# Other due times in the plan of the second loop: the batch behind stops while the batch ahead takes its maxima, and goes on beside its exponentials

## The chip, the cores and the metric

One core of a Trainium2 chip runs the whole program. The metric is the device time of one execution in microseconds; the kernel before was timed in three runs and one further execution was profiled. PE is TensorE, DVE VectorE, ACT ScalarE, POOL GpSimd and SP SyncE; PEld is PE's weight load.

## The reference

The reference is an audio tower of four layers on x of 4 x 750 x 64: a dilated convolution, and then four attention or state space blocks, each with a feed forward block behind it. The change touches the stretch of the first feed forward block and the second attention block. Cut to what matters there:

```
sx  = x @ hl_w + hl_b                           # four heads of 16
for each of 4 experts e, 4 heads n:             # a causal attention each
    o[e,n] = softmax(q[e,n] k[n]^T + mask) v[n] # 743 tokens
gate = softmax(o @ gate_w + gate_b) over e
f   = layernorm(sum_e gate[e] o[e] + sx); f = layernorm(f + fc2(relu(fc1(f))))
h   = h + f * softmax(f @ fgate_w)              # end of the block
y   = layernorm(layernorm(h)); xm = y @ Wx      # L1 attention, linear in the tokens
ks  = softmax over tokens(xm @ Wk); qs = softmax over 4(xm @ Wq)
a   = y + attention of ks, qs, xm; h = h + a + W2 gelu(W1 layernorm(a))
```

## The kernel before

The program has four loops over the four batches. Tokens lie in six tiles of 124 (744 columns, in two chunks of 372). The second loop is the one that changes.

A batch goes through the second loop in two halves. The half called f0 is the attention of the four experts and has three stages. In stacking (`pe_stack`, `act_stack`, `dve_stack`) the keys and the queries of four experts are projected, split into three bf16 parts and stacked: five stacks of four pieces, where the pieces 0, 2 and 3 share one PSUM buffer that ACT has to copy out (L870) before PE writes the next. In the scores (`attend_pe`, L932 to L939) PE makes score tiles of 2 heads, in 72 steps, into three PSUM buffers, with four spare 128 x 128 matmuls a step in turns 1 to 3 (L816, L939), and DVE takes the row maxima (L1042). The maxima are turned, ACT moves them (L1015), and SP copies them by DMA into the query tiles (L1008). In the exponentials PE makes the scores again, transposed (L980, L983), in two PSUM buffers; ACT takes 72 exponentials (L1029), two per group; PE multiplies a group's probabilities with the values (L997), and DVE copies an output out eight times (L1067). A group is one expert, one chunk of queries and one tile of keys: nine an expert, 36 in all, counted here from 0; "25a" is the first half of group 25.

The other half, m0 and then a1, turns the outputs back, gates and adds them, runs fc1 and fc2 with two norms by head (m0), and then the whole second attention block with its Gelu layer (a1). Almost every step of it waits for another engine.

There are five turns. Turn t runs f0 of batch t ("ahead") together with m0 and a1 of batch t - 1 ("behind"); turn 0 has no batch behind, and turn 4 has only that. `woven` merges the two programs for each engine when the kernel is built: each program yields a due time before each piece, `front` and `back` stretch these times, and the piece with the lowest due time comes next, so that every engine's queue is one fixed order. In its own time f0 stacks up to 43.5, takes scores to 93.5, and exponentials from 100.5 to 156.3; m0 runs from 0 to 48, a1 from 49 to 93.2. In turns 0 and 4 the times stay as they are (`natural`). PE's pieces of the batch behind get 0.6 more (`back_pe`).

ACT's table loads aren't written in the program: one is put ahead of every function that isn't in the table at hand. m0 and a1 want, in this order, Exp, Sqrt, Sqrt, Exp, Sqrt, Exp, Exp, Sqrt and Gelu (twice); Identity and Relu want none. f0 wants Exp only.

Of the kernel before, what the change touches and what calls it, by code (L numbers as in the profile page):

```python
# [141 lines left out]
def audio_tower(nc, x, pack, selectors, w2s, ups, out):  # L142
    ctx = ExitStack()
    with ctx:
# [2352 lines left out]


        def front(t):
            return 1.15 * t if t < 43.5 else 50 + 1.5 * (t - 43.5) if t < 93 else 124.25 + 1.05 * (t - 93)  # L2500

        def back(t):
            return 1.28 * t

        def back_pe(t):
            return back(t) + 0.6
# [29 lines left out]
        def _(pe):  # L2536
# [12 lines left out]
            for turn in range(TURNS):  # L2549
                at, alone = (natural if turn == 0 else front), turn == 0  # L2550
                to, last = (natural if turn == NIT else back_pe), turn == NIT
                turn_of(turn, f0_pe(pe, at, alone, 0 if alone else 4),
                        chain(m0_pe(pe, to, last), a1_pe(pe, to, last)))
                part_over(pe, 1, (0.8,), turn, TURNS)
# [13 lines left out]
        @block.scalar  # L2568
        def _(act):
            act.wait_ge(first_in, 16)  # L2570
            act.activation(nA0[:, :], P("a0_Alog"), ACT.Exp)
            act.activation(nA3[:, 0, :], P("a3f_Alog"), ACT.Exp)
            act.activation(nA3[:, 1, :], P("a3b_Alog"), ACT.Exp)
            act.drain().then_inc(S("A_exp"), 1)
            act.wait_ge(consts_ready, 1)
            batch[0] = 0
            conv_act(act)
            for it in batches():
                act.wait_ge(weights_in, 16 * (WCH - 1))
                scan0_act(act)  # L2580
                sx_act(act)
                part_over(act, 0)
            for turn in range(TURNS):
                at, to = (natural if turn == 0 else front), (natural if turn == NIT else back)
                turn_of(turn, f0_act(act, at), chain(m0_act(act, to), a1_act(act, to)))
                part_over(act, 1, None, turn, TURNS)
            for it in batches():
                ffn1_act(act)
                attn2_act(act)
                ffn2_act(act)  # L2590
                part_over(act, 2, None, it, TURNS)
            part_over(act, 2, None, NIT, TURNS)
            for it in batches():
                scan3_act(act)
                ffn3_act(act)
                part_over(act, 3)

        @block.vector
        def _(dve):
# [19 lines left out]
            for turn in range(TURNS):  # L2619
                at, to = (natural if turn == 0 else front), (natural if turn == NIT else back)  # L2620
                turn_of(turn, f0_dve(dve, at), chain(m0_dve(dve, to), a1_dve(dve, to)))
                part_over(dve, 1, None, turn, TURNS)
# [316 lines left out]
```

## Time and profile before

| | us |
|---|---|
| median of three runs | 3240.95 |
| lowest and highest | 3229.89, 3244.07 |
| profiled execution, time | 3234.46 |
| profiled execution, span | 3232.6 |

The span is the time from the first to the last instruction of the profiled execution; its time has 1.9 us more around it. The mean granted clock of TensorE is 0.876 of full speed, which is a mix of its two levels, 1.2 and 2.4 GHz. Times in the trace are counted from the start of the span. Turn 0 of the second loop ends at about 518 us, and turns 1, 2 and 3 begin at about 518, 747 and 978; turn 4 ends at 1309.

### The profile page before, as it was taken

Reading aid. Unit: us, or ns where it says so; the run is one execution under the profiler, and the core shown is the slowest. Engines: PE = TensorE matmul, PEld = TensorE weight load, DVE = VectorE, ACT = ScalarE, POOL = GpSimd, SP = SyncE. Lnnn points to the kernel's source line nnn. Section 1 sums busy time; section 2 is a strip of 40 time slices with the busy share of each in tenths; the row PEclk is TensorE's granted clock in tenths of the full one; section 3 lists DMA queues with packets and bytes.
Section 4 is the critical chain, followed back from the end, with each engine's and each line's share of the span. In section 5 each row is a group of like instructions: output and inputs, shape, how many; then the busy total and the mean of one; then the engine's idle time right before and its main releaser. Section 6 shows DMA issues by size and latency. Waiting matters only on the chain.

```text
span 3232.6 us, 48623 instructions
## 1 busy us (share of the span) xinstructions
PE 2745.6 (85%) x18789; PEld 1707.9 (53%) x18789; DVE 1830.9 (57%) x3221; ACT 1385.0 (43%) x2857; POOL 605.6 (19%) x463
## 2 busy tenths in 40 slices
PE   8988788887887888898888789788889788887978
PEld 5555354554654647676453445345345465564746
DVE  6777564735726814553453443245325958768595
ACT  4445324244253252332554454455413536454453
POOL 3444200000000000000212121122143503324051
PEclk9999777886886898899998788789889999989899
DMA  3000000000000000000000000000000000000000
GB/s 145 6 1 1 1 2 1 1 2 1 1 2 1 1 2 1 30 25 1 1 1 1 1 1 1 0 1 1 1 0 1 1 4 1 1 4 1 4 1 4
DMA packets 11072, 20.40 MB, mean 6 GB/s; under 512 B 9449, under 2 KB 9689, under 8 KB 9945
## 3 DMA queue, kind: packets, MB, share of 16 engines
q1 hardware_dynamic: 10840, 17.29, 1.5%
q8 instruction: 148, 2.42, 0.3%
q14 instruction: 84, 0.69, 0.1%
HBM read 16.17 MB, written 0.76 MB: 5 GB/s over the span
## 4 chain that ended last, share of the span: by engine, by line
PE 48%; DVE 20%; DVEq 8%; issue 7%; ACT 6%; ACTq 2%; POOLq 2%; POOL 1%; PEldq 1%; PEld 1%; DMA 1%; SPq 1%
PE psum L416 7%; DVEq L2438 5%; PE psum L436 4%; PE psum L1776 4%; DVE SCB L2439 4%; PE psum L1777 4%; DVE mx L1042 3%; PE psum L997 3%; PE psum L980 3%; PE psum L455 3%; PE psum L932 2%; ACT sx_all L1790 2%; PE psum L1710 2%; PE psum L843 1%; ACT SCB L1029 1%
## 5 line engine op out<-in xcount | busy, mean ns | idle before, releaser
L416 PE MATMUL psum<-identb 128*128 128x128 bf16 x6065 | 404.4, 234 | 22.6 <-DVEq L2394 14.4
L416 PEld LDWEIGHTS psum<-identb 128*128 128x128 bf16 x6065 | 388.8, 106 | 54.3 <-issue 32.4
L2379 POOL TENSOR_TENSOR SCB<-SCB,FB 128x744 f32<-128x744 f32 x128 | 226.3, 1768 | 487.1 <-DVE SCB L2439 462.5
L1790 ACT ACTIVATE sx_all<-psum,weights 124x64 f32<-124x64 f32 x1056 | 230.1, 329 | 141.9 <-PE psum L1777 139.2
L1042 DVE TENSOR_REDUCE mx<-psum 124x2 f32<-124x248 f32 (+2 forms) x360 | 253.4, 755 | 46.7 <-PE psum L939 23.9
L1835 POOL TENSOR_TENSOR weights<-sx_all 124x512 f32<-124x512 f32 x24 | 32.0, 1332 | 1313.5 <-ACTq L1792 1304.1
L1838 POOL TENSOR_TENSOR weights<-weights,sx_all 124x512 f32<-124x512 f32 x144 | 160.5, 1115 | 558.1 <-ACTq L1792 502.8
L1029 ACT ACTIVATE SCB<-psum 124x744 f32<-124x744 f32 x360 | 216.4, 650 | 108.4 <-PE psum L983 80.0
L932 PE MATMUL psum<-FB 96*124 96x124 bf16 (+2 forms) x720 | 191.2, 344 | 49.1 <-DVE mx L1042 39.2
L2439 DVE TENSOR_TENSOR_SCAN SCB<-SCB,psum 128x743 f32<-128x743 f32 x128 | 217.8, 1701 | 10.1 <-issue 0.9
L1777 PE MATMUL psum<-tree_w,weights 127*124 127x512 f32 x384 | 215.2, 643 | 0.0
L2286 PE MATMUL psum<-SCB,weights 128*128 128x372 f32 x512 | 183.9, 481 | 16.0 <-POOL SCB L2379 16.0
L980 PE MATMUL psum<-FB 99*124 99x372 bf16 x720 | 163.8, 311 | 36.1 <-DMA FB<-MR 22.6
L436 PE MATMUL psum<-FB,weights 64*128 64x372 f32 (+4 forms) x368 | 167.0, 597 | 23.2 <-ACTq L445 19.1
L980 PEld LDWEIGHTS psum<-FB 99*124 99x124 bf16 x720 | 91.1, 139 | 145.4 <-ACT SCB L1029 110.4
L402 ACT ACT_TABLE_LOAD x85 | 109.1, 1283 | 124.3 <-SPq L2688 99.8
L932 PEld LDWEIGHTS psum<-FB 96*124 96x124 bf16 x720 | 102.5, 158 | 101.1 <-DVE mx L1042 72.3
L1067 DVE COPY tree_w<-psum 128x372 f32<-128x372 f32 x32 | 17.4, 545 | 241.9 <-PEq L1002 241.9
L2277 PE MATMUL psum<-Hb,selbn 96*128 96x372 bf16 (+2 forms) x512 | 103.4, 324 | 58.0 <-DVE SCB L2439 55.7
L443 ACT ACTIVATE FB<-psum 128x372 f32<-128x372 f32 (+4 forms) x164 | 74.0, 474 | 175.9 <-PE psum L427 74.2
L770 POOL TENSOR_TENSOR SCB<-SCB,FB 128x744 f32<-128x744 f32 x64 | 112.9, 1765 | 164.1 <-DVE SCB L701 152.8
L1777 PEld LDWEIGHTS psum<-tree_w,weights 127*124 127x124 f32 x384 | 78.9, 205 | 108.7 <-issue 108.7
(446 smaller groups left out, 5346.3 us busy)
## 6 DMA issues: line engine op xcount, KB each, us to landing
weights<-pack_dram SPq DMA_DIRECT2D x3, 1497.0 KB, 10.4
tree_w<-selectors_dram SPq DMA_DIRECT2D x1, 2048.0 KB, 9.1
tree_w<-w2s_dram SPq DMA_DIRECT2D x1, 2048.0 KB
tree_w<-w2s_dram SPq DMA_DIRECT2D x1, 2032.0 KB
tree_w<-ups_dram SPq DMA_DIRECT2D x1, 1920.0 KB, 8.9
vtok<-x_dram SPq DMA_DIRECT2D x8, 186.0 KB
tree_w<-selectors_dram SPq DMA_DIRECT2D x1, 960.0 KB, 4.6
weights<-pack_dram SPq DMA_DIRECT2D x1, 790.0 KB, 4.0
```

Source lines behind the costliest of these rows:

```text
L416: pe.matmul(PS[:, bank, 384:512], identb[:, :], identb[:, :], start=True, stop=True)
L436: pe.matmul(ps[0:rows, 0:CH], weights, src[:, cols(c)], start=True, stop=True).then_inc(A.full, 1)
L932: ins = pe.matmul(ps[0:P0, m, 0:wd], Q6[0:96, e * NH + n, tcols(i)], K6[0:96, n, kc * CH:kc * CH + wd], start=True, stop=True)
L980: ins = pe.matmul(ps[0:P0, m, 0:wd], K6[0:99, n, tcols(j)], Q6[0:99, e * NH + n, c * CH + off:(c + 1) * CH], start=True, stop=True)
L1029: act.activation(PT[ku % 4][:, :, 0:wd], ps[0:P0, :, 0:wd], ACT.Exp).then_inc(SB.free, 1)
L1042: dve.tensor_reduce(mx[:, e, 2 * p:2 * p + 2, kc, i], ps[0:P0, :, 0:wd], AX.X, ALU.max).then_inc(SA.free, 1)
L1777: pe.matmul(ps[0:P0, :], lower[0:127, tcols(t)], W2N[0:127, 1, 512 * m:512 * m + 512], start=False, stop=True).then_inc(S("f2_full"), 1)
L1790: ins = act.activation(RING[g % 3][:, d, :], TREE_BANKS[g % 2][0:P0, d * D:(d + 1) * D], ACT.Identity, scale=TREE_X[b % 2][:, t, 8 * m + d ...
L2286: ins = pe.matmul(y[:, c, 0:CH], P("ident"), RC[i % 2][:, cols(c)], start=(i == 0), stop=(i == n - 1))
L2379: pool.tensor_tensor(RC[k % 2], RS[k % 2], CS[k % 2], ALU.mult).then_inc(S(f"a3{dn}_read"), 1)
L2438: dve.drain()
L2439: dve.tensor_tensor_scan(fl(RS[k % 2]), fl(RA[k % 2]), fl(ps), 0.0, ALU.mult, ALU.add).then_inc(S(f"a3{dn}_scanned"), 1)
```

## The change

Two functions change, which stretch the due times of turns 1 to 3. Before, the due times of m0 and a1 ran at an even 1.28 up to 119.3, beside stacking (to 50) and scores (to 124). After, the pieces of m0 up to 40 of its own time (through the first half of the second norm) get due times up to 56, as stacking does; the rest of m0 and all of a1 begin at 110, where the maxima of the batch ahead end (109.5), and run to 176.5, beside the exponentials (118.25 to 188). No instruction is added or taken away by hand.

```
         def front(t):
-            return 1.15 * t if t < 43.5 else 50 + 1.5 * (t - 43.5) if t < 93 else 124.25 + 1.05 * (t - 93)
+            return 1.3 * t if t < 43.5 else 56.5 + 1.06 * (t - 43.5) if t < 93.5 else 109.5 + 1.25 * (t - 93.5)

         def back(t):
-            return 1.28 * t
+            return 1.4 * t if t < 40 else 110 + 1.25 * (t - 40)

         def back_pe(t):
             return back(t) + 0.6
```

## Rows read from the trace of the kernel before

**Rows 1.** The page's busy time and share of the span of each engine.

```profile
PE 2745.6 (85%) x18789; PEld 1707.9 (53%) x18789; DVE 1830.9 (57%) x3221; ACT 1385.0 (43%) x2857; POOL 605.6 (19%) x463
```

**Rows 2.** Windows by stage: length, busy of PE, PEld, DVE, ACT, POOL; PEclk; DMA.

```profile
518.50:587.50 69.00, 50.14 (x282) 27.99 (x282) 46.00 (x75) 26.66 (x43) 0.00 (x0) 0.60 0.00 1
587.50:682.20 94.70, 78.55 (x668) 61.26 (x668) 76.23 (x166) 18.05 (x30) 0.00 (x0) 0.88 0.00 1
682.20:746.30 64.10, 56.51 (x536) 28.44 (x537) 4.36 (x8) 45.32 (x74) 0.00 (x0) 0.92 0.01 2
...
400.60:455.30 54.70, 48.23 (x274) 35.31 (x275) 51.16 (x81) 0.03 (x1) 0.00 (x0) 0.64 0.00 1
455.30:517.10 61.80, 57.35 (x596) 30.37 (x594) 3.82 (x7) 45.18 (x74) 0.00 (x0) 1.00 0.01 3
...
817.30:912.60 95.30, 79.51 (x668) 61.98 (x668) 75.98 (x166) 18.19 (x29) 0.00 (x0) 0.88 0.00 1
```

**Rows 3.** Groups of DVE, 587.3 to 681: busy, mean ns, idle before.

```profile
L1042 DVE TENSOR_REDUCE mx<-psum 124x2 f32<-124x744 f32 (+2 forms) x72 | 51.5, 755 | 9.2 <-PE psum L939 7.5
```

**Rows 4.** Timeline of ACT, turn 0: second and third expert's first exponentials.

```profile
475.50 2.69 ACT L1029 ACTIVATE SCB<-psum 124x744 f32<-124x744 f32 x4 [0.71 <-PE psum L983]
...
489.53 0.79 ACT L1029 ACTIVATE SCB<-psum 124x744 f32<-124x744 f32 x1 [0.71 <-PE psum L983]
```

**Rows 5.** Timeline of DVE: first maximum of turn 0 and of turn 1.

```profile
401.34 0.84 DVE L1042 TENSOR_REDUCE mx<-psum 124x2 f32<-124x248 f32 x2 [3.21 <-PE psum L935]
...
590.84 0.41 DVE L1042 TENSOR_REDUCE mx<-psum 124x2 f32<-124x248 f32 x1
```

**Rows 6.** Timeline of ACT: maxima rows of turns 0, 1; an exponential.

```profile
455.27 0.78 ACT L1015 ACTIVATE MR<-psum 48x744 bf16<-48x744 f32 x1 [54.80 <-PE psum L954]
...
682.16 0.78 ACT L1015 ACTIVATE MR<-psum 48x744 bf16<-48x744 f32 x1 [12.85 <-PE psum L954]
...
688.37 0.79 ACT L1029 ACTIVATE SCB<-psum 124x744 f32<-124x744 f32 x1 [4.12 <-PE psum L983]
```

**Rows 7.** Timeline of PE at the start of turn 1's scores: two score steps.

```profile
594.91 0.83 PE L932 MATMUL psum<-FB 96*124 96x372 bf16 x2
...
595.96 0.56 PE L932 MATMUL psum<-FB 96*124 96x372 bf16 x1
```

**Rows 8.** Timeline of ACT, turn 1's stacking: copy, fx turned, copy.

```profile
574.31 0.79 ACT L870 ACTIVATE FB<-psum 96x744 bf16<-96x744 f32 x1 [0.91 <-PE psum L843]
577.50 1.09 ACT L443 ACTIVATE tree_w<-psum 64x372 f32<-64x372 f32 x2 [2.40 <-PE psum L427]
578.87 0.79 ACT L870 ACTIVATE FB<-psum 96x744 bf16<-96x744 f32 x1 [0.28 <-PE psum L843]
```

**Rows 9.** Timeline of the last turn: norm's end (DVE), softmax's Exp (ACT).

```profile
1246.88 0.30 DVE L1213 RECIPROCAL st_rstd<-st_std 124x24 f32<-124x24 f32 x1 [0.29 <-ACT st_std L1184]
...
1252.88 0.22 ACT L1189 ACTIVATE lg<-lg 124x24 f32<-124x24 f32 x1 [0.95 <-DVE lg L1323]
```

**Rows 10.** Groups of PE, 587.3 to 681: costliest and least, batch behind.

```profile
L436 PE MATMUL psum<-FB,weights 64*128 64x372 f32 x16 | 6.1, 498 | 0.0
...
L1405 PE MATMUL psum<-weights,tree_w 32*128 32x32 f32 x2 | 0.3, 232 | 0.0
```

**Rows 11.** Groups of ACT in turn 1's scores: the costliest and the least.

```profile
L443 ACT ACTIVATE tree_w<-psum,weights 128x372 f32<-128x372 f32 x8 | 4.5, 569 | 4.2 <-PE psum L436 4.1
...
L1471 ACT ACTIVATION_READ_ACCUMULATOR tree_w<-tree_w,ksm 32x1 f32 x1 | 0.2, 185 | 0.0
```

**Rows 12.** Timeline of ACT in turn 1: the Gelu's table load and the Gelu.

```profile
664.50 1.28 ACT L443 ACT_TABLE_LOAD   x1
665.80 0.57 ACT L443 ACTIVATE tree_w<-psum,weights 128x372 f32<-128x372 f32 x1
```

**Rows 13.** Windows in turn 1's scores: PE nearly idle, and the next.

```profile
605.00:609.00 4.00, 0.93 (x7) 0.68 (x8) 3.66 (x19) 0.21 (x1) 0.00 (x0) 0.80 0.00 0
609.00:613.00 4.00, 3.86 (x28) 3.28 (x28) 3.93 (x7) 0.00 (x0) 0.00 (x0) 0.50 0.01 2
```
## The prediction

> **What bounds the kernel now.** I read the page's engine shares first: PE is busy for 85% of the span, no other engine for more than 57% [rows 1]. That is an average over four loops, and the change touches one, so I then cut the second loop into stages with the windows view [rows 2]. Call a batch's three stages stacking (projections and splits), scores (score matmuls on PE, 72 maxima on DVE), and exponentials (72 exponentials on ACT with PE's transposed scores and value products). Turn 0 has no batch behind it, so its stages are "alone": scores 54.7 us, exponentials 61.8. In turn 1 the batch behind is laid under stacking and scores, and scores take 94.7 us (95.3 in turn 2) while exponentials stay at 64.1 [rows 2]. So in turns 1 to 3 the batch behind costs some 40 us of scores each.
>
> What ends last in each stage? In the scores it is DVE: the 72 reductions alone are 51.5 us, DVE is busy 76.2 of 94.7, and it sat idle ahead of them for 9.2 [rows 2, 3]. In the exponentials DVE has almost nothing (4.4 us), which looks like room. But PE is the bound there: in turn 0, 57.4 us busy of 61.8 at full clock, the rest nearly all ahead of the first exponential [rows 2]. PE and ACT go in lockstep through two score buffers. One expert's nine groups take 14.03 us (start to start) [rows 4], and ACT, 45.2 us busy in the stage, has short gaps between groups in which it waits for PE; PE has none to speak of. So the change moves work from a stage bound by DVE to one bound by PE, and the question is what it costs PE and ACT there.
>
> **The change, part by part.** It alters no instruction but the automatic table loads; it alters the order in which three engines run two programs. I worked out the orders by sorting the due times. SP and POOL have no part in it: SP's three copies of the maxima rows stay where they are, POOL only signals.
>
> *Scores become shorter.* Between 56 and 110 of the new plan the batch behind has no entry, so DVE has only the reductions. From the first reduction to ACT's move of the maxima rows turn 0 takes 455.27 - 401.34 = 53.9 us; turn 1 takes 682.16 - 590.84 = 91.3 [rows 5, 6]. PE still has its four spare matmuls a step, and the stage begins at 1.2 GHz, as stacking ends there (mean 0.60) [rows 2]; at that clock a full step takes PE 595.96 - 594.91 = 1.05 us against a mean of 0.755 for one of DVE's reductions [rows 3, 7]. Three score buffers cover most of that, and I add 1.0 us. Gain 91.3 - 53.9 - 1.0 = 36.4 us a turn; bounds 37.4 (nothing added) and 27 (36 of the 72 steps at 1.2 GHz, each 1.05 - 0.755 = 0.3 longer, 10.6 in all).
>
> *Stacking is reordered a little.* DVE still does the first half of m0's second norm ahead of its first maximum, at 590.84 [rows 5]. But on ACT the Sqrt of the first norm now comes before a split it used to follow, the turned fx before a copy of stack 3 (it came after: the copy at 574.31, the turn at 577.50), and the fc1 Relu before the next copy (it came after 578.87) [rows 8]. Each copy frees the one buffer that PE's next stack needs, and fx itself is no earlier. Moving the copy from 574.31 behind the turn, which ends at 578.6, puts it about 4 us late; part of this vanishes since fc2 now runs ahead of a stack on PE. I take 2.3 us lost, bounds 0 and 3.5.
>
> *The gate half of m0 is hidden.* The norm's end, the fout turn, the fg tokens and the softmax's Exp now follow the maxima on DVE and ACT. Alone this chain takes 1252.88 - 1246.88 = 6.0 us up to that Exp [rows 9]. The maxima rows travel meanwhile: 688.37 - 682.16 = 6.2 us pass between their move and the first exponential [rows 6]. So it costs nothing; without that cover it would cost its 6 us.
>
> *a1 goes under the exponentials.* PE: the lines view of the scores in turn 1 has 13 groups of the batch behind, 6.1 us to 0.3, together 24.7 without the fg tokens and the fout turn; less the tails that run beside the next matmul I take 23 [rows 10]. As PE is the bound, all 23 us lengthen the stage. By the new order they fall between group 4 and group 28 of 36, so nothing hangs over the end, and the last residual add is covered.
>
> ACT: the same view has 16 groups there, 4.5 us to 0.2 [rows 11]: eight Identity and Gelu moves 4.5, four of the two turns 2.4, the k Exp with its neighbours 1.9, q's parts 1.2, two Sqrt 0.4, and table loads at 1.28 each [rows 12]. Before, a whole turn had seven loads and only the last stood before an exponential, within the wait for the copies. Now Sqrt is wanted after group 2 and after the first half of group 22, Gelu after the first halves of groups 25 and 26; every time Exp has to come back, so eight loads, 10.3 us, stand in ACT's queue between exponentials. ACT gets 20.7 us in all. Queued behind each are the exponentials, for which PE waits after at most one further half group.
>
> How much of that makes PE stand? Each Sqrt visit holds ACT for 1.28 + 0.2 + 1.28 = 2.8 us with no work of a1 next in PE's queue: 2.6 each, 5.2 in all. The Gelu visits hold it from the end of 25a: load, wait for W1, moves, load back, two small exponentials, the same again; 26b ends 9.0 us on instead of 1.6, so 7.4, of which PE fills 3.0 with W1: 4.4. The k Exp 1.9 less 0.5 of slack: 1.4. The turns and moves fall beside PE's own inserted pieces: another 1.4. Sum 12.4. The stage grows by 23 + 12.4 = 35.4 us. Bounds: 23 (all of ACT's part beside PE's) and 44 (23 + 20.7, none beside).
>
> *The clock.* When PE stands, it can lose its clock: in turn 1 it was busy for 0.93 us of 605 to 609, and 609 to 613 ran at a granted 0.50, which is 1.2 GHz [rows 13]. The stalls above are of that size. I take 1.5 us a turn, bounds 0 and 6.
>
> *Sum.* -36.4 + 2.3 + 35.4 + 1.5 = +2.8 us a turn; three turns +8.4. The profiled execution took 3234.46 us (span 3232.6), so 3243 by its own time. The median of the runs is 6.5 above it, so I predict 3249.
>
> One rule of the Trainium skill speaks against the change. By its page "ScalarE: Activation LUTs" (Table sets: the hidden batching unit) activations should be batched by table set, and a switch costs its 1.28 us load plus a drain, 2.66 in all. The trace has the load at 664.50 and the Gelu at 665.80, 1.30 later, so here the second half isn't seen [rows 12]. By the price of this page of the Trainium skill the eight switches would cost 8 x 1.38 = 11.0 us a turn more, and the sum would be +13.8 a turn, +41 in all, an estimate.
>
> **Rivals.**
> *A, the forecast:* the stage bound by PE gives back what the scores gain. Own range 3233 to 3265.
> *B, faster:* ACT's work falls beside PE's. For it: in each group ACT has slack (45.2 busy of 61.8), and while PE runs inserted f32 matmuls ACT has more. Then the 12.4 us of stalls go: -36.4 + 2.3 + 23 = -11 a turn, 3241 - 33 = 3208. It decides if the stage stays under some 90 us. Against it: the Sqrt visits have no PE work beside them, and the lookahead is one half group.
> *C, slower by the clock:* without the f32 pieces PE has less to do in the scores, and falls to 1.2 GHz between bursts, as turn 0 shows with its mean of 0.64 in this stage [rows 2]. There DVE set the pace none the less, but without spare matmuls; with them PE at half clock is slower than DVE. Half the stage at half clock is the bound above, 9.6 us more than I took: 2.8 + 9.6 = +12.4 a turn, 3241 + 37 = 3278. It decides from about a quarter of the stage on. Against it: the spare matmuls, which turn 0 lacks.
> *D, slower by the tables:* each of the eight switches empties ACT as well, and the price is as if the load came twice: 8 x 1.28 more, +10.2 a turn, 3249 + 31 = 3280. The trace speaks against it [rows 12]. The Trainium skill's page named above gives nearly that price.
>
> That the plan isn't followed I exclude: the queues are fixed when the kernel is built.
>
> **Numbers.** A 0.45, B 0.26, C 0.22, D 0.07. Half a per cent, 16 us, is about what a measurement of this kernel can tell from no change. Of A some 0.33 lies within it and 0.12 above; B is faster; C and D slower. Faster 0.26, same 0.34, slower 0.40 (0.01 of B's and C's edges counts as same). The range reaches 5 us past B and 8 past D: 3203 to 3288.
>
> **What would show it.** Right: scores in turns 1 to 3 of 55 to 60 us with no work of m0 or a1 in DVE's queue between maxima; exponentials of 97 to 105 us; two Sqrt and two Gelu loads among the exponentials with Exp loads behind; first exponential still about 6 us after the maxima rows. Wrong: exponentials under 90 (B); scores above 62 with a granted clock well under 0.8 (C); more than 1.3 us between a load and the next activation (D); or a stacking stage off by more than 4 us, which I placed only by reordering.

## The result and the profile after

The changed kernel is slower: a median of 3285.66 us in four runs (3284.05 to 3294.47) against 3238.57 for the kernel before in four runs (3229.89 to 3244.07), a ratio of 1.0153 with a 95% interval of 1.0124 to 1.0183. The forecast was 3249, 0.25% above the median that it started from. The time lies inside the range of 3203 to 3288, but the range reached that far only for rivals C and D, whose mechanisms are not what happened. What the three turns grew beyond the forecast comes for the most part from a term that I had put at 1.5 us a turn, the clock.

The page of the kernel after, engine shares, hardly differs from [rows 1], PE's 51.3 us more busy time aside, though the program has as many matmuls as before:

```profile
PE 2796.9 (85%) x18789; PEld 1730.1 (53%) x18789; DVE 1829.9 (56%) x3221; ACT 1399.3 (43%) x2866; POOL 607.0 (18%) x463
```

ACT has nine instructions more, 2866 against 2857 in the page's count: nothing but table loads. The stages of turn 1 after, in the windows view (the columns of [rows 2]):

```profile
523.70:597.00 73.30, 51.06 (x297) 28.29 (x295) 49.17 (x81) 26.47 (x43) 0.00 (x0) 0.60 0.00 1
597.00:652.40 55.40, 47.90 (x524) 39.45 (x521) 51.98 (x84) 0.22 (x1) 0.00 (x0) 0.96 0.01 1
652.40:763.30 110.90, 97.40 (x674) 53.31 (x675) 25.68 (x85) 67.67 (x105) 0.00 (x0) 0.79 0.01 2
```

I cut all turns at the same three marks: DVE's first instruction of a turn (its pad copy), DVE's first maximum, ACT's move of the maxima rows, and the next turn's first. The mean of turns 1 to 3 in each profile:

| us a turn | before | after | change | forecast |
|---|---|---|---|---|
| stacking | 73.4 | 75.5 | +2.2 | +2.3 |
| scores | 91.7 | 55.0 | -36.6 | -36.4 |
| exponentials | 64.6 | 110.9 | +46.3 | +36.9 |
| turn | 229.7 | 241.5 | +11.8 | +2.8 |

The forecast of the exponentials is 35.4 plus the 1.5 of the clock.

Stacking and scores came as forecast. DVE's maxima in turn 1 after (group of DVE, 597 to 652.4) now follow one another; the idle time ahead of them was 9.2 us in [rows 3]:

```profile
L1042 DVE TENSOR_REDUCE mx<-psum 124x2 f32<-124x744 f32 (+2 forms) x72 | 49.3, 754 | 2.5 <-PE psum L939 2.5
```

The gate half of m0 is nearly hidden. ACT's timeline from the maxima rows to the first exponential, turn 1 after (start, duration, engine, line, instruction, the idle time before it):

```profile
652.42 0.78 ACT L1015 ACTIVATE MR<-psum 48x744 bf16<-48x744 f32 x1 [55.05 <-PE psum L954]
...
655.88 1.28 ACT L1189 ACT_TABLE_LOAD   x1
659.29 0.22 ACT L1189 ACTIVATE lg<-lg 124x24 f32<-124x24 f32 x1 [2.13 <-DVE lg L1323]
659.56 2.35 ACT L1029 ACTIVATE SCB<-psum 124x744 f32<-124x744 f32 x3
```

From the rows' move to the first exponential 659.56 - 652.42 = 7.1 us pass, against 6.2 in [rows 6]: 0.9 lost, where I had nothing. The gate half's Exp comes at 659.29, once DVE is done with `lg`, and the first exponential is queued behind it.

The exponentials are where the forecast broke: 110.9 us, where 97 to 105 were to show that it was right. Below, a visit is a load of another table with its activations and the load of Exp behind them, two loads in all, and a stand is a stretch in which PE waits for ACT. ACT later in the stage, at the second Sqrt and the two Gelu visits, just as the plan was read:

```profile
720.96 1.28 ACT L1484 ACT_TABLE_LOAD   x1
722.26 0.21 ACT L1484 ACTIVATE st_std<-st_var 124x6 f32<-124x6 f32 x1
722.48 1.28 ACT L1029 ACT_TABLE_LOAD   x1
...
731.85 1.28 ACT L443 ACT_TABLE_LOAD   x1
733.14 1.03 ACT L443 ACTIVATE tree_w<-psum,weights 128x372 f32<-128x372 f32 x2
734.19 1.28 ACT L1029 ACT_TABLE_LOAD   x1
735.49 0.85 ACT L1029 ACTIVATE SCB<-psum 124x496 f32<-124x496 f32 x2
736.36 1.28 ACT L443 ACT_TABLE_LOAD   x1
737.65 1.03 ACT L443 ACTIVATE tree_w<-psum,weights 128x372 f32<-128x372 f32 x2
738.84 1.28 ACT L1029 ACT_TABLE_LOAD   x1 [0.15 <-issue]
```

PE's timeline of the same stage; the bracket is PE's idle time and what ended it:

```profile
668.53 0.88 PE L980 MATMUL psum<-FB 99*124 99x372 bf16 x2 [2.42 <-ACT SCB L1029]
...
696.30 0.53 PE L980 MATMUL psum<-FB 99*124 99x372 bf16 x2 [1.64 <-ACT SCB L1029]
...
702.99 3.82 PE L1397 MATMUL psum<-tree_w,xn 124*32 124x256 f32 x12
...
724.62 0.53 PE L980 MATMUL psum<-FB 99*124 99x372 bf16 x2 [2.60 <-ACT SCB L1029]
...
740.56 0.57 PE L980 MATMUL psum<-FB 99*124 99x372 bf16 x1 [1.75 <-ACT SCB L1029]
...
742.35 5.22 PE L455 MATMUL psum<-weights,tree_w 128*124 128x64 f32 x24
```

The stands are where the plan put them: behind the first Sqrt (2.42 us), the k Exp (1.64), the second Sqrt (2.60) and the Gelu visits (1.75, with 0.47 and 0.84 in the 7 us ahead). And this is what PE's granted clock does there (windows view, turn 1 after, PEclk third from the end):

```profile
664.00:668.00 4.00, 2.11 (x26) 1.07 (x24) 1.75 (x5) 3.79 (x6) 0.00 (x0) 0.93 0.00 0
668.00:672.00 4.00, 3.47 (x18) 1.96 (x18) 0.19 (x1) 3.54 (x6) 0.00 (x0) 0.50 0.00 0
...
699.00:705.00 6.00, 6.00 (x26) 2.64 (x26) 2.08 (x6) 2.63 (x4) 0.00 (x0) 0.50 0.01 3
...
726.00:730.00 4.00, 4.00 (x27) 2.66 (x24) 0.00 (x0) 1.60 (x3) 0.00 (x0) 0.62 0.00 0
732.00:736.00 4.00, 2.81 (x11) 1.17 (x10) 0.00 (x0) 3.96 (x6) 0.00 (x0) 0.98 0.00 0
...
736.00:752.00 16.00, 13.99 (x84) 9.66 (x84) 1.10 (x2) 7.71 (x13) 0.00 (x0) 0.50 0.01 2
```

At each of the first three stands PE comes to be granted 0.50, which is 1.2 GHz, for some microseconds; behind the k Exp it does so 2 us after the stand's end. At the Gelu visits the 0.50 is there from 736, so ahead of the 1.75 us stand, and lasts 16 us. In those 16 us lie W2's 24 token matmuls, which took 5.22 us. The whole stage has a mean clock of 0.79, against 0.92 in [rows 2]; both kernels begin it with some 10 to 12 us at 0.50.

### The profile page after: what moved, and what is told of

It is laid out like the page before. It is cut to its first block, busy times and chain, and to the rows that moved or that the text cites. A ratio compares the mean times of both kernels' runs of the same rounds, so it can differ in the third digit from the quotient of the medians.

```text
span 3282.1 us, 48632 instructions
## 1 busy us (share of the span) xinstructions
PE 2796.9 (85%) x18789; PEld 1730.1 (53%) x18789; DVE 1829.9 (56%) x3221; ACT 1399.3 (43%) x2866; POOL 607.0 (18%) x463
## 3 DMA queue, kind: packets, MB, share of 16 engines
q8 instruction: 148, 2.42, 0.3%
## 4 chain that ended last, share of the span: by engine, by line
PE 49%; DVE 20%; ACT 8%; DVEq 8%; issue 6%; ACTq 2%; POOLq 2%; PEldq 1%; POOL 1%; PEld 1%; SPq 1%; DMA 1%
PE psum L416 7%; DVE mx L1042 6%; DVEq L2438 5%; PE psum L436 4%; PE psum L1776 4%; PE psum L1777 4%; DVE SCB L2439 4%; PE psum L980 4%; PE psum L997 3%; PE psum L455 3%; ACT sx_all L1790 2%; PE psum L1710 2%; PE psum L843 2%; ACT FB L870 1%; PE psum L427 1%
## 5 line engine op out<-in xcount | busy, mean ns | idle before, releaser
L416 PE MATMUL psum<-identb 128*128 128x128 bf16 x6065 | 413.6, 237 | 22.5 <-DVEq L2394 14.4
L416 PEld LDWEIGHTS psum<-identb 128*128 128x128 bf16 x6065 | 398.0, 108 | 54.3 <-issue 32.5
L1042 DVE TENSOR_REDUCE mx<-psum 124x2 f32<-124x248 f32 (+2 forms) x360 | 246.8, 754 | 24.9 <-PE psum L935 17.0
L980 PE MATMUL psum<-FB 99*124 99x372 bf16 x720 | 184.4, 338 | 44.6 <-ACT SCB L1029 35.4
L932 PE MATMUL psum<-FB 96*124 96x124 bf16 (+2 forms) x720 | 181.2, 330 | 25.8 <-DVE mx L1042 14.7
L980 PEld LDWEIGHTS psum<-FB 99*124 99x124 bf16 x720 | 99.3, 151 | 165.6 <-ACT SCB L1029 124.1
L997 PE MATMUL psum<-SCB,vtok 124*32 124x372 f32 (+2 forms) x1440 | 139.2, 463 | 0.0
## 6 DMA issues: line engine op xcount, KB each, us to landing
weights<-pack_dram SPq DMA_DIRECT2D x3, 1497.0 KB, 10.6
```

The source lines that it names most:

```text
L416: pe.matmul(PS[:, bank, 384:512], identb[:, :], identb[:, :], start=True, stop=True)
L932: ins = pe.matmul(ps[0:P0, m, 0:wd], Q6[0:96, e * NH + n, tcols(i)], K6[0:96, n, kc * CH:kc * CH + wd], start=True, stop=True)
L980: ins = pe.matmul(ps[0:P0, m, 0:wd], K6[0:99, n, tcols(j)], Q6[0:99, e * NH + n, c * CH + off:(c + 1) * CH], start=True, stop=True)
L997: ins = pe.matmul(obank[32 * n:32 * n + 32, off:CH], vtok[:, j, 32 * n:32 * n + 32], PT[(2 * g - 2 + n // 2) % 4][:, n % 2, 0:CH - off], s ...
L1042: dve.tensor_reduce(mx[:, e, 2 * p:2 * p + 2, kc, i], ps[0:P0, :, 0:wd], AX.X, ALU.max).then_inc(SA.free, 1)
```

## The experiments

Theory 1: the exponentials' unforeseen growth is PE's clock, lost at each stand behind a table visit and missing in the work that follows. Theory 2, the rival: the table visits and ACT's work hold the stage, as forecast but larger, and the clock is beside the point. Five of the kernels below (spare matmuls in the stands, both without table visits, one Gelu visit alone, logarithms alone) have one execution each; for them the lengths of the stage in three turns count, not the time.

**Spare matmuls in the stands** (kernel after; so many of the score steps' spare matmuls ahead of a group's half, in turns 1 to 3, once the bank that they write is free):

```diff
+        WARM = {(4, 0): 36, (13, 0): 26, (23, 1): 40, (26, 1): 12, (27, 1): 26}
...
+                        if pace and (g, p) in WARM:
+                            pe.wait_ge(OC.free, OC.n_put - 1)
+                            spare(pe, OC.slots[(OC.n_put - OC.put_base) % 2], WARM[g, p])
```

> The changed kernel, with spare 128x128 matmuls put in PE's queue where PE stood for ACT in the exponentials of turns 1 to 3: 36 ahead of group 4, 26 ahead of 13, 40 ahead of 23's second half, 12 and 26 ahead of the second halves of 26 and 27 (into a PSUM bank that nobody reads then). The order of everything else stays. Theory 1 (each stand of PE drops its clock to 1.2 GHz and the work behind it then runs at half speed): the granted clock of the exponentials rises from 0.79 to over 0.9, and the stage shrinks from 110.9 us to 98 to 102, the total by 27 to 38 us. Theory 2 (the clock falls for another reason, the f32 pieces of a1, or costs nothing since PE would wait anyway): stage 109 to 113 us, total within 8 us of the changed kernel.

Measured: 3262.3 us, with the kernel before at 3235.07 on the same chip. That is 23.4 us below the median of the kernel after, where theory 1 wanted 27 to 38. Exponentials took 100.1, 105.0 and 103.0 us, a turn 233.9 on average. The windows of turn 1: the whole stage, then the stretch behind the first Sqrt and that behind the Gelu visits.

```profile
654.30:754.40 100.10, 93.21 (x814) 54.41 (x815) 25.71 (x85) 67.40 (x105) 0.00 (x0) 0.92 0.01 2
...
668.00:676.00 8.00, 7.01 (x77) 4.29 (x70) 1.71 (x4) 6.44 (x10) 0.00 (x0) 1.00 0.00 0
...
734.00:752.00 18.00, 16.08 (x167) 9.84 (x166) 1.65 (x3) 12.97 (x21) 0.00 (x0) 1.00 0.01 2
```

PE runs 140 matmuls more and is busy for 4.2 us less. No table load went. Its clock is 1.00 behind the Gelu visits, and W2's tokens there took little more than half the time:

```profile
738.27 2.81 PE L455 MATMUL psum<-weights,tree_w 128*124 128x64 f32 x24
```

Theory 2's 109 to 113 is out, and a1's f32 pieces are not the cause: in turn 1 they all ran, and behind the first 12 us the clock was 1.00 but for 3 us at the second Sqrt (718 to 721). Theory 1's range of 98 to 102 holds in turn 1 alone. In turns 2 and 3 the clock was down for longer, at the start (to 902 in turn 2) or late in the stage (970 to 977; 1206 to 1212 in turn 3), and there 5.9 and 8.0 us came back in place of 10.8.

**No table visits** (kernel after; Identity in the place of a1's two Sqrts, as shown for the first, and of both Gelus; the result lacks the square roots and the Gelu):

```diff
-            act.activation(st_std[:, 0:2 * T], st_var[:, 0:2 * T], ACT.Sqrt).then_inc(S("a1_n_std"), 1)
+            act.activation(st_std[:, 0:2 * T], st_var[:, 0:2 * T], ACT.Identity).then_inc(S("a1_n_std"), 1)
...
-            act_empty(act, M, Y[1], 128, func=ACT.Gelu, bias=P("a1_W1b", 0, 1))
+            act_empty(act, M, Y[1], 128, func=ACT.Identity, bias=P("a1_W1b", 0, 1))
...
```

> The changed kernel with the two Sqrt and the two Gelu of the second attention block computed as Identity, which leaves the square roots and the Gelu out of the result: no table load stands among the exponentials, all else keeps its place. Theory 1 (stands and the falls they cause): the three stands of PE at groups 3/4, 22/23 and 26/27 vanish (8 us) and with them three of the four falls of the clock (some 13 us), so the stage goes from 110.9 us to 88 to 93; only the fall behind the k Exp (near group 13) stays. Theory 2 (the loads cost only the time that ACT is held): 8 to 10 us less, 101 to 103, and the clock still falls in as many places.

Measured: 3217.12 us against 3235.07. The exponentials took 89.9 us in each turn, within theory 1's range:

```profile
653.30:743.20 89.90, 83.22 (x673) 45.84 (x674) 25.63 (x85) 56.69 (x97) 0.00 (x0) 0.93 0.01 2
```

Against the stage after, PE did the same matmuls (673 records, 674 there) in 83.2 us instead of 97.4, and stood for 6.7 instead of 13.5. So of 21.0 us, 14.2 are the same instructions run slower, and 6.8 are stands. The k Exp still makes PE stand, for 1.64 us as in the kernel after; this time no fall followed (1.00 from 666 to 743), which theory 1 had not expected:

```profile
693.30 0.53 PE L980 MATMUL psum<-FB 99*124 99x372 bf16 x2 [1.64 <-ACT SCB L1029]
```

**No table visits and a spare stretch behind the k Exp** (on top of the edit above; 26 ahead of group 13):

```diff
+        WARM = {(13, 0): 26}
```

> As the run without tables (square roots and Gelu of the second attention block left out), with 26 spare matmuls ahead of group 13 as well, behind the k Exp. Theory 1: the last fall goes too, clock of the stage above 0.93, stage 86 to 90 us, which is the 64 us of before and the 23 us of inserted PE work. Theory 2: no difference to the run without tables.

Measured: 3217.15 us, exponentials 90.0, 89.9 and 89.9, the same as without. That is theory 2's "no difference". There was no fall left to prevent, so this part of theory 1 missed: here the k Exp's stand costs no clock.

**One visit to the Gelu table, without and with spare matmuls** (kernel after; the second half of W1 on PE and the second Gelu on ACT one group earlier, so that both Gelus come one behind the other; the second kernel has the last line too):

```diff
-            yield at(87)
+            yield at(85.9)
...
-            yield at(87.6)
+            yield at(86.45)
...
+        WARM = {(4, 0): 36, (13, 0): 26, (23, 1): 40, (27, 1): 26}
```

> The changed kernel with its two Gelu visits made one: W1's second half follows its first on PE and the second Gelu move the first on ACT, in turns 1 to 3, so two loads fewer stand among the exponentials. Theory 1 (stands make falls of the clock): 2.6 us of loads go, the second of PE's stands near group 26 goes, the fall remains; the exponentials go from 110.9 us to 104 to 108. Theory 2 (only the loads count): 108.

> One Gelu visit and the spare matmuls where PE stands, in the changed order, all of the computation kept. Theory 1: exponentials 96 to 100 us in the turns where no fall is left, so the turns take 226 to 233 us against 229.7 of before: no slower than before by more than 0.5%, and no faster by more than 0.5%. Theory 2: as with one Gelu visit alone, 104 to 108.

Measured: 3266.54 us and exponentials of 113.5, 109.6 and 108.1 us without, mostly above both theories' numbers; with spare matmuls 3264.27 us in 4 runs (ratio to the kernel before 1.009, 1.0065 to 1.0115) and 101.5, 102.5 and 103.6, between theory 1's 96 to 100 and theory 2's 104 to 108. Two loads less brought nothing in turn 1: in the one visit ACT waits 0.52 us between the Gelus for W1, and PE stays at 0.50 from 736 to 759. With the same loads the spare matmuls took 7.8 us off the stage on average, which theory 2 doesn't allow. They missed one stand, as I had put them a half group too late (ahead of 27b), and 0.50 stayed there from 737 to 744. The stand, in turn 1:

```profile
739.15 0.36 PE L985 MATMUL psum<-FB 99*124 99x124 bf16 x1 [2.33 <-ACT SCB L1034]
```

**Square roots by logarithm** (kernel after; the same for the second):

```diff
-            act.activation(st_std[:, 0:2 * T], st_var[:, 0:2 * T], ACT.Sqrt).then_inc(S("a1_n_std"), 1)
+            act.activation(st_std[:, 0:2 * T], st_var[:, 0:2 * T], ACT.Ln)
+            act.drain()
+            act.activation(st_std[:, 0:2 * T], st_std[:, 0:2 * T], ACT.Exp, scale=0.5).then_inc(S("a1_n_std"), 1)
```

> The kernel after, with the two square roots of a1 taken as exp(0.5 ln x): Ln and then Exp, in place of Sqrt. If one table holds both functions, the first visit needs one load (Ln) and no load back, and the second visit none, so five table loads stand among a turn's exponentials in place of eight. Theory 1 (a table visit makes PE stand, and each stand is followed by several microseconds at 1.2 GHz): the stand of 2.60 us at the second visit goes with its half clock, and the first one shrinks from 2.42 us: exponentials 102 to 106 us a turn in place of 111. Theory 2 (the visits hold ACT, the clock has no part): only the loads' time goes, 3 x 1.28 = 3.8 us: 107 to 108. If Exp is loaded again behind each Ln, nothing changes: 111 to 112.

Measured: 3275.78 us, exponentials 111.1, 110.0 and 110.6, against 110.9 after: nothing changed to speak of, the third case. ACT, first visit of turn 1:

```profile
664.03 1.28 ACT L1460 ACT_TABLE_LOAD   x1
665.33 0.21 ACT L1460 ACTIVATE st_std<-st_var 124x12 f32<-124x12 f32 x1
665.59 1.28 ACT L1462 ACT_TABLE_LOAD   x1
666.89 0.21 ACT L1462 ACTIVATE st_std<-st_std 124x12 f32<-124x12 f32 x1
```

The Trainium skill, page "ScalarE: Activation LUTs" (Table sets: the hidden batching unit), says that Ln and then Exp need one load, as one set holds both. The automatic loads here put Exp's own behind Ln each time, at both visits; the measurement decides.

**All of it together** (kernel after with the logarithms, the one Gelu visit, spare matmuls, and 3.5 us of them ahead of the maxima rows):

```diff
+        WARM = {(4, 0): 16, (13, 0): 26, (26, 1): 40}
...
-            elif fill:
-                pe_fill(pe, 1.5, (SA.n_put - SA.put_base - 2) % (top // 2) * 2)
+            elif fill or pace:
+                pe_fill(pe, 3.5 if pace else 1.5, (SA.n_put - SA.put_base - 2) % (top // 2) * 2)
```

> The kernel after with all that the runs so far point to: the square roots by Ln and Exp, one visit to the Gelu table, spare matmuls of PE in the stands that are left (16 ahead of group 4, 26 ahead of group 13, 40 ahead of the second half of group 26), and 3.5 us of spare matmuls while PE waits for the last maxima. Theory 1: without table visits the stage took 89.9 us; the one Ln load adds about 1.5, the Gelu visit about 4, and the first exponentials no longer start at 1.2 GHz, about 3 us less: 91 to 95 us, a turn of 220 to 225 against 229.7 before, and a time 0.4 to 0.9% below the kernel before. Theory 2 (the clock has no part): the spare matmuls bring nothing: exponentials of 97 us or more, and no faster than before.

Measured: 3246.69 us, ratio 1.0025 (1.0009 to 1.004); exponentials 100.4, 99.8 and 99.7, in the fastest of the twelve executions. By its numbers this is theory 2's outcome, 97 or more and no faster than before, and theory 1's 91 to 95 missed: its forecast leaned on the load that the logarithms didn't save, and on a stage that begins at full clock, while in turn 1 the 0.50 only came later (659 to 668). But theory 2's reason fails, for the spare matmuls did bring something: the stage is 10.6 us shorter than with the logarithms alone, and the one Gelu visit alone had brought 0.6. At the second visit, where, counting on the logarithms, I had put no spare matmuls, PE stands and its clock falls (0.50 from 724 to 730):

```profile
723.60 0.88 PE L985 MATMUL psum<-FB 99*124 99x372 bf16 x2 [2.73 <-ACT SCB L1034]
```

Behind group 26, where the spare matmuls now lay ahead of the right half, no fall is left in turn 1 (1.00 from 731 to 756); in turns 2 and 3 one of some 3 us stays there (966 to 969; 1198 to 1201). The whole turn is 232.3 against 241.5 after.

**Only the end of a1 beside the maxima's travel** (kernel before; turns 1 to 3):

```diff
         def back(t):
-            return 1.28 * t
+            return 126 + 0.3 * (t - 89) if t >= 89 or t == 83 else 1.28 * t
```

> The kernel before, with only the last three pieces of the batch behind moved, in turns 1 to 3: DVE's two adds to h, PE's W2 tokens and DVE's residual add come after the maxima, in the 6 us in which the maxima rows travel, instead of among the maxima. If that gap is free, as it was for the gate half in the changed kernel, the scores lose 1.2 + 0.5 us of DVE work and the 3.1 us for which DVE waited around the W2 tokens (1.92 and 1.23), and the exponentials keep their 64 us: 3 to 5 us a turn, 9 to 15 us faster in all (0.3 to 0.5%). Rival: the W2 tokens run at 1.2 GHz there (5 us) and hold back the first transposed score, so the exponentials grow by what the scores lose, and the time is the same.

Measured: 3226.35 us in 12 runs, ratio 0.9984 (0.9969 to 0.9999), a gain of some 5 us where 9 to 15 were expected. In the profiled execution the turns are shorter by the 3 to 5 us expected (225.4 in place of 229.7): the scores take 88.0 us in place of 91.7, the exponentials 64.7, so the rival is out. In the wait for the maxima's copies PE does W2 at no cost, though at 1.2 GHz, as it stood for 4.10 us just before:

```profile
690.00 0.79 PE L954 MATMUL psum<-identb,M 124*48 124x124 bf16 x6 [4.10 <-DVEq L1058]
690.71 5.22 PE L455 MATMUL psum<-weights,tree_w 128*124 128x64 f32 x24
```

**The same with PE kept busy in the waits around the maxima rows** (on top of the edit above; ahead of the maxima rows as in "All of it together", and ahead of the first exponential's scores):

```diff
-            elif fill:
+            elif fill or pace:
                 pe_fill(pe, 4.0, top - 1)
```

> The kernel before, with the end of a1 (W2, its residual and the adds of a) beside the maxima's travel as in e4_tail_in_gap, and with spare matmuls in the two waits of PE around the maxima rows in turns 1 to 3: 3.5 us ahead of the rows' turn, 4.0 us ahead of the first exponential's scores. In the kernel before PE waits 4.75 and 5.15 us there, and the exponentials begin at 1.2 GHz, to about 694 us in turn 1. Theory 1 (a stand is paid for afterwards in clock): exponentials 61 to 63 us in place of 64.7, so 0.1 to 0.3% below e4_tail_in_gap, ratio to the kernel before 0.995 to 0.998. Theory 2 (the clock behind a stand costs nothing, since ACT sets the pace of the first groups): exponentials 64 to 65, and the ratio of e4_tail_in_gap, 0.998.

Measured: 3220.21 us in 10 runs, ratio 0.9957 (0.9938 to 0.9976): faster by 0.4% than the kernel before. The clock is 1.00 throughout the exponentials; PE's timeline, and the stage:

```profile
680.33 3.35 PE L416 MATMUL psum<-identb 128*128 128x128 bf16 x57
683.60 0.51 PE L954 MATMUL psum<-identb,M 124*48 124x124 bf16 x6
684.04 2.81 PE L455 MATMUL psum<-weights,tree_w 128*124 128x64 f32 x24
686.69 3.96 PE L416 MATMUL psum<-identb 128*128 128x128 bf16 x68
```

```profile
684.10:747.90 63.80, 60.74 (x633) 33.69 (x633) 5.46 (x10) 45.20 (x74) 0.00 (x0) 1.00 0.01 2
```

The stage is 63.8 us long in place of 64.7, between theory 1's 61 to 63 and theory 2's 64 to 65. From the first exponential on it is 1.6 shorter (58.5 to 56.8), but the second fill was too long and put that exponential off from 6.2 to 7.0 us behind the rows. The stage's 0.9 us a turn are 2.6 in three turns, and the three turns of the one profiled execution are no shorter than in the run above (677.0 and 676.1); the two ratios' intervals overlap, so how much of the gain is the fill's is not settled.

## Why the prediction was wrong

**Where it held.** The scores' -36.4 (measured -36.6) and stacking's +2.3 (+2.2; 0.8 to 2.8 by turn, in its bounds of 0 to 3.5). The inserted work of PE with the k Exp, turns and moves, 23 + 1.4 + 1.4 = 25.8: without table visits the stage grows by 89.9 - 64.6 = 25.3, of which 0.9 is the first exponential's delay, that had no term. The visits were where the order by due times put them, and three stands had about the length of their terms: 2.42 and 2.60 us for 2.6 each at the Sqrts, 1.64 for 1.4 at the k Exp.

**The step that failed is the clock term of the sum: 1.5 us a turn, bounds 0 and 6.** In turn 1 spare matmuls alone, with all eight loads kept, took 110.9 to 100.1: 10.8 us. Turns 2 and 3 gave back 5.9 and 8.0, with falls that stayed, so these are what the clock cost at the least. The other reading, PE's longer busy time for the same matmuls, gives 14.2 in turn 1. So the term is 11 to 14 us in that turn, above its upper bound in both readings. I had the row that should have told me: [rows 13] shows 0.50 behind a wait. The 1.5 was not worked out from it, and is less than one such stretch, as 4 us at half speed are 2 us of work lost. Each of the three stands at the Sqrts and the k Exp has such a stretch, and the Gelu visits have 16 us, in which W2 alone, 24 f32 matmuls, loses 5.22 - 2.81 = 2.4 us.

**The stalls were not the step that failed.** Two Sqrt and two Gelu visits were forecast at 5.2 + 4.4 = 9.6; they are 10.2 by the spare-matmul run (100.1 - 89.9) and 6.8 by PE's idle time, one above and one below. With 10.8 in the place of the clock's 1.5 the sum is 2.8 + 9.3 = +12.1 us a turn, where +11.8 was measured. Read by PE's busy and idle time instead, the stage's growth of 46.3 is 25.3 that the run without table visits has too, 6.8 more of stands and 14.2 of slower matmuls.

**The rivals.** B (faster, ACT beside PE) is refuted by an exponential stage of 110.9 where it wanted under 90; it describes the run without table visits, 3217, not this kernel. C had the sign and, by luck, nearly the time, 3278, but put the clock into the wrong stage: the scores ran at 0.96, and it was the exponentials that lost theirs. D is refuted as a mechanism: at all eight loads the next activation starts 1.29 to 1.30 us after the load's start, as in [rows 12], and ACT is idle for 0.15 us at the most ahead of one. The Trainium skill's page "ScalarE: Activation LUTs" (Table sets: the hidden batching unit) has the rule to batch activations by table set. The runs agree with its direction: without table visits the stage is 21.0 us shorter, though the two Gelus in one visit saved only 0.6 on average. The price for a switch on the same page of the Trainium skill (What ACT_TABLE_LOAD costs), 2.66 us with the drain, is not seen at any of the eight. That the sum worked out from it, +13.8 us a turn, comes near +11.8 is luck; what the switches cost came through PE.

**What stays open.** Three turns give 35.5 us of the 49.5 by which the profiled executions differ (spans 3282.1 and 3232.6). The other 14.0 lie in code that the change doesn't touch: 5.4 ahead of turn 1, the rest behind turn 3. Such stretches vary by themselves. The start of turn 1 came at 518.3 in the kernel before and at 530.0 and 523.5 in two kernels with the same code up to there; from the end of turn 3 on it took 2025.3 us before, 2033.9 after, and 2018.7 to 2037.0 in the three other kernels with the same code there (spare matmuls in the stands, and the last two experiments). But the two medians differ by 47.1 as well, so I can't say that all of it is chance. And it isn't shown why the k Exp's 1.64 us is followed by a fall in the kernel after and not in that without table visits. The visits alone are not the reason: in turn 3 of the run with one Gelu visit the same stand, 1.64 us to 1180.04, lost no clock either (1.00 from 1160 to 1206).

## What to carry to other kernels

When work moves into a stage that TensorE bounds, price each wait that it makes twice: the wait, and then the f32 and bf16 matmuls behind it at half speed. Not every stand here lost its clock, so the second price is a risk with a size, and not a certainty. The trace of before has the price where PE already waits: read the clock of the stretch behind that wait, and count the stands that the change makes. Spare matmuls have to lie in the stand itself: a half group too late they left it as it was. Where PE already waits, as behind the maxima rows, a short piece of leftover work cost the next stage nothing (64.7 against 64.6 us), and a fill that was too long put the first exponential off by 0.8.

## What the runs showed of the hardware

- In turn 1 of the kernel after stands of 2.42, 1.64 and 2.60 us each came with a granted 0.50 for 3 to 7 us, and the Gelu visits, with stands of 0.47, 0.84 and 1.75, with 16 us of it; the same 1.64 us came with none in the kernel without table visits.
- PE busy time is no fixed cost of a stage: 674 matmul records took 97.4 us, and 814 records, the same and 140 spare ones, 93.2.
- W2's 24 f32 matmuls (128 x 124 by 128 x 64) took 5.22 us at 1.2 GHz and 2.81 at 2.4.
- Ln and then Exp cost two table loads of 1.28 us with the automatic loads, with nothing but a drain between them.
